# Last heads routed directly, fewer barriers between phases, later bias waits and paired fills in a four-phase block kernel

### What is the reference?

```
x = x + layernorm(front(layernorm(x)))           # conv gates, decay scan, projection
u = layernorm(x)
q, k, v = split(u @ w_qkv)
o = softmax(causal(q @ k.T / 4)) @ v             # 16 heads of 16
h = layernorm(u + o @ w_o, g1, b1)
pick the 2 best of 8 experts from softmax(h @ wg), weights scaled to sum 1
h1 = gelu(h @ w1[e] + bb1[e]);  y = h1 @ w2[e] + bb2[e]
x = x + layernorm(layernorm(h + sum of weighted y, g2, b2))
```

### What was edited?

- The semaphores of attention, experts and final are kept by one owner and cleared once at the very end. The front's are cleared by GpSimd within the attention phase, behind its setup. So each seam has one barrier.
- For the last chunk, 12 of the 16 heads are read from DRAM in 24 transfers during the last unit, and the last unit's 4 heads go in 12 transfers from one place of on-chip memory (SBUF) to another. The reciprocal, the multiply and the split of that chunk are done in two halves of 256 queries, and each half of the projection waits for its own half only. The statistics of a half follow its sum directly.
- The expert phase waits for its two biases where they are first used: the first GELU for one, the first result for the other.
- The constant is written as single-precision elements that hold two half-precision ones, and the fills of chunks 2 to 7 are done between units, one before the second unit of chunks 0 to 5.

```diff
-            send_o(UNITS - 1)
-            for b in range(2):
-                sp.wait_ge(o_sent[b], 16 * GROUP * UNITS // 2)
-            rows_early(EARLY)
+            first_heads()
+            last_heads()
+            sp.wait_ge(routed[EARLY % 2], LATE_INS)
...
+            def first_heads():
+                b, heads = EARLY % 2, HEADS - GROUP
+                sp.wait_ge(s["proj"], 2 * (EARLY - 1))
+                sp.wait_ge(s["oN"], EARLY - 1)
+                for u in range(UNITS - 4, UNITS - 1):
+                    sp.wait_ge(o_sent[u % 2], 16 * GROUP * (u // 2 + 1))
+                for d in range(HD // DH):
+                    at = slice(d * HEADS, d * HEADS + heads)
+                    for k in range(DH):
+                        sp.dma_start(oT[at, b, k], oT_d[EARLY, k * (HD // DH) + d, 0:heads]).then_inc(routed[b], 16)
+                    sp.dma_start(rz[at, b], oT_d[EARLY, HD, 0:heads]).then_inc(routed[b], 16)
+            def last_heads():
+                b, u = EARLY % 2, UNITS - 1
+                sp.wait_ge(s["o"], UNITS)
+                for g in range(GROUP):
+                    at = slice(HEADS - GROUP + g, P, HEADS)
+                    z_row = osb[g * VW + HD:g * VW + HD + 1, u % 2, :]
+                    sp.dma_start(rz[at, b], z_row.unsqueeze(1).broadcast_to([1, HD // DH, CHUNK])).then_inc(routed[b], 16)
+                    for k in range(DH):
+                        row = g * VW + k * (HD // DH)
+                        sp.dma_start(oT[at, b, k], osb[row:row + HD // DH, u % 2, :]).then_inc(routed[b], 16)
...
-                pool.memset(Kt[:, :, q * CHUNK:(q + 1) * CHUNK], ONE).then_inc(s["ones"], 1)
+                pool.memset(Kt[:, :, q * CHUNK:(q + 1) * CHUNK].bitcast(F32), TWO_ONES).then_inc(s["ones"], 1)
...
-            for q in range(2, CHUNKS):
-                ones(q)
+            for x in spent.sems:
+                pool.sem_clear(x)
...
+                if g == 1 and q + 2 < CHUNKS:
+                    ones(q + 2)
                 causal(u)
...
+            def late(j):
+                b, n, at = EARLY % 2, EARLY + j, slice(j * CHUNK // 2, (j + 1) * CHUNK // 2)
+                dve.wait_ge(routed[b], LATE_INS)
+                dve.reciprocal(rz[:, b, at], rz[:, b, at]).then_inc(s["recip"], 1)
...
-            act.wait_ge(s["consts"], 32)      # expert phase, ScalarE
-            dve.wait_ge(s["consts"], 32)      # expert phase, VectorE
+                if isinstance(t, int) and t == 0:
+                    act.wait_ge(s["bias1"], 16)      # in gelu
+                if isinstance(t, int) and t == 0:
+                    dve.wait_ge(s["bias2"], 16)      # in result
...
-        m.clear()                             # at the end of each of the four phases
```

More of the change, by code:

```diff
@@ L1 @@
+import struct
 from contextlib import ExitStack
@@ L59, with __init__ @@
 class Memory:
-    def __init__(self, nc, ctx, tag):
+    def __init__(self, nc, ctx, tag, root=None):
         self.nc, self.ctx, self.tag, self.sems = nc, ctx, tag, []
+        self.root = root or self
     def sb(self, name, shape, dt=F32):
@@ L71, in sem @@
     def sem(self, name):
-        self.sems.append(self.ctx.enter_context(self.nc.semaphore(f"{self.tag}_{name}")))
-        return self.sems[-1]
+        root = self.root
+        root.sems.append(root.ctx.enter_context(self.nc.semaphore(f"{self.tag}_{name}")))
+        return root.sems[-1]
     def clear(self):
@@ L93, in slab_of, with front_phase @@
     return W[k][:, :, e * n:(e + 1) * n, :]
-def front_phase(nc, queued, ident, x_in, gate_w, gate_b, cand_w, cand_b, log_decay, out_wT, out_b, norm_w, w_qkv,
+def front_phase(nc, root, queued, ident, x_in, gate_w, gate_b, cand_w, cand_b, log_decay, out_wT, out_b, norm_w, w_qkv,
                 x1_d, u2_d, qk_d, v_d):
     with ExitStack() as ctx:
-        m = Memory(nc, ctx, "f")
+        m = Memory(nc, ctx, "f", root)
         X = m.sb("X", [P, TILES, D])
@@ L542 @@
 ONE = 16384.0
+TWO_ONES = struct.unpack("f", struct.pack("2e", ONE, ONE))[0]
 VW = 32
@@ L635, in walk @@
     yield "out", UNITS - 1
[L636 to L639, removed]
+    for j in range(2):
+        yield "late", j
+        yield "project", (EARLY, j)
     for what in ("moments", "deviation", "affine", "turnh", "gate", "choose", "count", "place"):
@@ L642, in walk, with attention_phase @@
     yield "table", EARLY
-def attention_phase(nc, queued, ident, rt, raw, W, weight, expert_of, expert_f, row_of, u2_d, w_o, g1, b1, wg, qk_d, v_d,
+def attention_phase(nc, root, spent, queued, ident, rt, raw, W, weight, expert_of, expert_f, row_of, u2_d, w_o, g1, b1, wg, qk_d, v_d,
                     oT_d, rz_d, places_d, w1, w2, wt_d):
@@ L660, in attention_phase @@
     with ExitStack() as ctx:
-        m = Memory(nc, ctx, "a")
+        m = Memory(nc, ctx, "a", root)
         half = raw.shape[1] // 2
@@ L744, in attention_phase @@
         INS = 16 * (DH + 1)
+        LATE_INS = INS * (EARLY // 2) + 16 * (DH + 1) * (HD // DH + GROUP)
         C1, C2 = 11, 6
@@ L826, in rows_early @@
                 ge(sp, s["oN"], c - 1)
[L827 to L831, removed]
+                sp.wait_ge(s["rz_out"], 16 * (c + 1))
+                sp.dma_start(rz[:, b], rz_d[c].partition_broadcast(HD // DH)).then_inc(routed[b], 16)
+            def first_heads():
[19 more added lines that the diff above has]
+                        sp.dma_start(oT[at, b, k], osb[row:row + HD // DH, u % 2, :]).then_inc(routed[b], 16)
             def u2_early(c):
@@ L1101, in norm @@
                 dve.wait_ge(routed[b], INS * (c // 2 + 1))
-                ge(dve, s["recip"], int(c == EARLY))
                 dve.tensor_tensor(oT[:, b], oT[:, b], rz[:, b].unsqueeze(1).broadcast_to([P, DH, CHUNK]), ALU.mult)\
@@ L1109, in norm @@
                 dve.tensor_tensor(oS[:, 1], oT[:, b], oS[:, 0], ALU.subtract).then_inc(s["oL"], 1)
-            def reciprocal(c):
-                dve.wait_ge(routed[c % 2], INS * (c // 2 + 1))
-                dve.reciprocal(rz[:, c % 2], rz[:, c % 2]).then_inc(s["recip"], 1)
+            def late(j):
+                b, n, at = EARLY % 2, EARLY + j, slice(j * CHUNK // 2, (j + 1) * CHUNK // 2)
+                dve.wait_ge(routed[b], LATE_INS)
+                dve.reciprocal(rz[:, b, at], rz[:, b, at]).then_inc(s["recip"], 1)
+                dve.wait_ge(s["recip"], j + 1)
+                dve.tensor_tensor(oT[:, b, :, at], oT[:, b, :, at],
+                                  rz[:, b, at].unsqueeze(1).broadcast_to([P, DH, CHUNK // 2]), ALU.mult)\
+                   .then_inc(s["oN"], 1)
+                dve.wait_ge(s["oN"], n + 1)
+                dve.wait_ge(s["proj"], 2 * EARLY)
+                dve.tensor_copy(oS[:, 0, :, at], oT[:, b, :, at]).then_inc(s["oH"], 1)
+                dve.wait_ge(s["oH"], n + 1)
+                dve.tensor_tensor(oS[:, 1, :, at], oT[:, b, :, at], oS[:, 0, :, at], ALU.subtract).then_inc(s["oL"], 1)
             def moments(c):
@@ L1121, in moments @@
                     dve.scalar_tensor_tensor(two, Y[j], 1 / W_SCALE, two, ALU.mult, ALU.add).then_inc(s["a"], 1)
[L1122 to L1125, removed]
+                    dve.wait_ge(s["a"], 2 * c + (j + 1))
+                    for t in (2 * j, 2 * j + 1):
+                        dve.bn_stats(st[:, t], u2[:, b, t]).then_inc(s["st"], 1)
                 pause(dve, s["st"], TPC * (c + 1), s["passed"])
@@ L1227, in _ @@
                     norm(which)
-                elif what == "reciprocal":
-                    reciprocal(which)
+                elif what == "late":
+                    late(which)
                 elif what == "table":
@@ L1317, in project @@
             def project(c, j):
-                pe.wait_ge(s["oL"], c + 1)
+                pe.wait_ge(s["oL"], c + 1 + (j if c == EARLY else 0))
                 if c == 0:
@@ L1386, in attention_phase, with expert_phase @@
         body.close()
-        m.clear()
-def expert_phase(nc, queued, ident, rt, W, places_d, bb1, bb2, expert_of, expert_f, row_of, ys_d):
+def expert_phase(nc, root, queued, ident, rt, W, places_d, bb1, bb2, expert_of, expert_f, row_of, ys_d):
     AHEAD = 4
@@ L1400, in expert_phase @@
     with ExitStack() as ctx:
-        m = Memory(nc, ctx, "e")
+        m = Memory(nc, ctx, "e", root)
         bias1 = rt["tri"][:, :].bitcast(F32)
@@ L1416, in expert_phase @@
         s = {n: m.sem(n) for n in (
-            "consts x0 x1 second token slot tr xh xl up gelu gh gl down y").split()}
+            "bias1 bias2 x0 x1 second token slot tr xh xl up gelu gh gl down y").split()}
         x_in = (s["x0"], s["x1"])
@@ L1450, in load @@
                 if isinstance(t, int) and t == 1:
-                    sp.dma_start(bias1, bb1).then_inc(s["consts"], 16)
-                    sp.dma_start(bias2[:, :, :], bb2.partition_broadcast(P)).then_inc(s["consts"], 16)
+                    sp.dma_start(bias1, bb1).then_inc(s["bias1"], 16)
```

(19 more changed lines are left out.)

### What does the profiler show before the change?

The page is one execution under the profiler, slowest core; times in us unless marked ns, Lnnn a source line. Parts: engine busy times, 40 slices in busy tenths (PEclk is TensorE's granted clock), DMA queues, the critical chain, the costliest instruction groups (busy, mean ns, idle before and its releaser), DMA issues. The chain is left out here.

```text
span 2571.8 us, 51133 instructions
## 1 busy us (share of the span) xinstructions
PE 2154.0 (84%) x19173; PEld 963.6 (37%) x19174; DVE 1892.2 (74%) x2512; ACT 1469.3 (57%) x2047; POOL 657.3 (26%) x753
## 2 busy tenths in 40 slices
PE   3888746989999999999999999999885499999930
PEld 2444421222222222222222222222342399999820
DVE  7776524788889988998999999998774344444456
ACT  1344322567677777777777777888673233333335
POOL 4000015125535234222220000000054233333313
PEclk9899876799899999999999999999886699999965
DMA  2022234342523322411130000002154411111162
GB/s 86 28 72 83 83 84 78 55 102 100 127 99 120 83 71 90 103 62 61 50 78 29 28 17 28 1 29 69 53 180 172 162 50 49 49 49 49 39 203 76
DMA packets 103773, 196.03 MB, mean 76 GB/s; under 512 B 11552, under 2 KB 71456, under 8 KB 101408
## 3 DMA queue, kind: packets, MB, share of 16 engines
q1 hardware_dynamic: 79120, 99.64, 14.4%
q0 software_dynamic: 24464, 93.78, 10.6%
HBM read 91.67 MB, written 101.58 MB: 75 GB/s over the span
## 5 line engine op out<-in xcount | busy, mean ns | idle before, releaser
L1020 ACT ACTIVATE raw<-a_R 128x1024 f32<-128x1024 f32 (+3 forms) x1152 | 1090.2, 953 | 407.1 <-PE a_R L1266 380.2
L1083 DVE TENSOR_REDUCE a_mx<-a_R 128x2 f32<-128x1024 f32 (+1 forms) x1024 | 1188.9, 1204 | 155.7 <-PE a_R L1282 64.9
L1311 PE MATMUL a_O<-raw 128*17 128x256 f32 (+4 forms) x8960 | 702.6, 386 | 26.9 <-ACT raw L1020 17.9
L1282 PE MATMUL a_R<-raw,a_Q 48*128 48x512 f16 (+3 forms) x2304 | 439.3, 378 | 96.3 <-DMA raw<-v_d 30.5
L1266 PE MATMUL a_R<-a_Q,raw 49*128 49x512 f16 (+3 forms) x2304 | 440.7, 379 | 22.7 <-DVE a_mx L1083 16.3
L926 POOL TENSOR_SCALAR_AFFINE_SELECT raw<-raw 128x256 f32<-128x256 f32 x256 | 103.9, 406 | 1051.6 <-ACT raw L1020 1050.2
L1266 PEld LDWEIGHTS a_R<-a_Q,raw 49*128 49x128 f16 x2304 | 111.5, 93 | 497.4 <-issue 244.3
L1499 ACT ACTIVATE e_g<-e_H,k_tri 128x256 f32<-128x256 f32 x312 | 130.7, 470 | 265.1 <-PE e_H L1551 265.1
L1311 PEld LDWEIGHTS a_O<-raw 128*17 128x17 f32 x8960 | 152.3, 96 | 293.7 <-issue 227.5
L1282 PEld LDWEIGHTS a_R<-raw,a_Q 48*128 48x128 f16 x2304 | 112.0, 94 | 287.5 <-ACT raw L1020 163.1
L1551 PE MATMUL e_H<-e_xT,raw 128*128 128x256 f16 x1872 | 212.7, 274 | 6.1 <-DVE e_xT L1508 6.1
(11 more groups left out here) (219 smaller groups left out, 1677.3 us busy)
## 6 DMA issues: line engine op xcount, KB each, us to landing
places_d<-k_h POOLq DMA_DIRECT2D x45, 780.0 KB, 7.2
k_h<-in_w POOLq DMA_DIRECT2D x16, 1024.0 KB, 6.3
wt_d<-a_parts POOLq DMA_DIRECT2D x16, 1024.0 KB, 4.5
raw<-wt_d SPq DMA_DIRECT2D x16, 1024.0 KB, 16.6
e_x<-places_d SPq DMA_DIRECT2D x39, 260.0 KB, 2.8
qk_d<-f_parts SPq DMA_DIRECT2D x8, 1024.0 KB, 5.4
a_Q<-qk_d SPq DMA_DIRECT2D x48, 128.0 KB, 5.0
raw<-qk_d SPq DMA_DIRECT2D x48, 128.0 KB, 9.5
```

The lines of the kernel that those rows point to most:

```text
L1020: act.activation(Pt[:, n % P_SLOTS, :, c0:], R[:, 2 * slot:2 * slot + 2, c0:], ACT.Exp, scale=HD ** -0.5 / (QK_SCALE * QK_SCALE)).then_inc ...
L1083: dve.tensor_reduce(row.rearrange("p (b a t) -> p b a t", b=2, a=2)[:, :, pr, t], R[:, 2 * slot:2 * slot + 2, 0:width], AX.X, ALU.max).the ...
L1282: mm = pe.matmul(R[:, 2 * slot + b, at:at + width], queries(q)[rows, pair, t * P:(t + 1) * P], Kt[rows, pair, kk * CHUNK:kk * CHUNK + widt ...
L1311: mm = pe.matmul(O[h * VW:h * VW + HD + 1, cols], V[:, kk * TPC + j, g * GROUP + h, :], Pt[:, (2 * step + h // 2) % P_SLOTS, h % 2, cols], ...
```

### What were the times without the change?

| | before |
|---|---|
| median of 3 runs | 2569.83 us (2565.74 to 2580.21) |
| profiled execution | 2574.22 us, span 2571.8 us |
| TensorE busy | 2154.0 us (84%) |
| VectorE busy | 1892.2 us (74%) |
| ScalarE busy | 1469.3 us (57%) |
| GpSimd busy | 657.3 us (26%) |
| front's barrier to the end of its clear | 369.6 to 373.2 us |
| first exponent of attention | 419.55 us |
| last exponent of attention | 1958.70 us |
| last routing result on VectorE | 2011.66 us |
| attention's barrier to the end of its clear | 2018.6 to 2022.9 us |
| first expert matmul (L1551) | 2035.74 us |
| experts' barrier to the end of its clear | 2468.4 to 2469.4 us |
| last two clears | 2569.3 to 2571.7 us |

### What was expected?

The kernel was taken as a chain of four phases, so savings at the seams, where engines idle, reach the end. Gains 5.4 + 7.5 + 0.5 + 5.5 less 1.5 made 17.4 us, so 2552.4 us, range 2544 to 2563.

### Did it help?

The kernel now needs 0.93% less time.

The changed kernel took 2549.05 us (median of 4, 2546.6 to 2552.06) against 2570.91 us (2565.74 to 2580.21) for the kernel before on the same chip. The ratio is 0.9907, with a 95% interval of 0.989 to 0.9925: some 22 us less. The profiled executions have spans of 2547.7 and 2571.8 us, 24.1 us apart.

The account below looks back on a forecast made before the run.

Parts of the forecast that it names:

- issue price: Tail of attention: each of the twelve direct transfers was taken to cost about 0.45 us to issue.
- landing time: Tail of attention: the direct transfers were taken to need 3 to 8 us to land.
- The first seam: Front's last work to first score maximum: clear of about 3.6 us moved beside loads, first fill halved to 1.75 us; gain 5.4 us.
- The tail of attention: Last outputs to first projection: direct transfers and working in halves together gain 7.5 us.
- The direct transfers: Tail of attention: twelve transfers replace the wait for the store, so the reciprocal begins at 1970 to 1974; gain 2 to 7 us.
- The halves: Tail of attention: the first projection starts after about 3.4 us, not 6.7 us; gain 3 us.
- The clears: Phase ends beyond the front's: 4.3 and 1.0 us won, about 5.2 us lost at the end; net gain 0.5 us with barriers.
- The biases: Start of the experts: ScalarE no longer waits for the bias after the transposed tokens are ready; gain 5.5 us.
- The fills between the units: Attention units: six fills, some 10.5 us of GpSimd time, most of it idle; charge 1.5 us.

### Why was the prediction right?

The forecast was 2552.4 us with a range of 2544 to 2563 us, and 2549.05 us were measured, faster by 0.9% where 0.7% were forecast. That the number came so close is in part luck: two effects that the sum lacked, 7.1 us won and 4.1 us lost, left only 3.0 us between them, and inside the tail of attention an issue price set too low and a landing time set too high pulled in opposite directions.

The main cause is that work left the seams, where the engines had almost nothing else to do. Of the 24.1 us between the two traces, 21.2 lie there. Three parts carry it, each shown by a run that undid it alone in the changed kernel:

- With the front's clear alone back in a block of its own, the kernel took 2559.11 us, ratio 0.9935 against 0.9898 to 0.9907 for the changed kernel. Counted from the front's last store to the end of the span its trace is 10.0 us longer. Of these, 4.5 lie between the front's last store and the first exponent (54.36 against 49.82 us), 5.4 in the attention units behind it, by a way that stays open. This is the largest part.
- With the last chunk through DRAM and in one piece, it took 2556.47 us, ratio 0.9926; the routing of that chunk then ended 50.6 us after the last unit, not 42.2 us, and the trace was 7.2 us longer from the front's last store on.
- With both biases awaited early, it took 2554.3 us, ratio 0.9919; from the first token load to the first expert matmul it was 10.50 us, not 5.52 us.

The last two were measured on a chip on which the kernel before took 2576.02 us. Their ratios have intervals that overlap that of the changed kernel, so the size of each part is read from the traces.

Step by step:

- **The first seam**: 5.4 us were forecast, from a clear of 3.6 us and a first fill halved from 3.5 to 1.75 us. From the front's last store to the first exponent the time fell from 56.01 to 49.82 us, by 6.2 us. The fill's size held: it took 1.82 us, and restoring the old fills cost 2.0 us here. The clear was put too low, since restoring it cost 4.5 us. The Trainium skill, in "VectorE: DVE Perf Modes", section "Zero memsets can be issued as uint32 (trn2)", says of VectorE that a memset takes one cycle per element whatever its type. GpSimd's fills bear out a price per element here: 3.50 us for 4096 half-precision elements, 1.82 us for 2048 of single precision.
- **The tail of attention**: 7.5 us were forecast and 9.0 us measured, from the end of the last unit to the last routing result (51.24 to 42.21 us). The direct transfers gave 6.5 us (forecast 2 to 7), but not by the terms of the forecast. Twelve issues at 0.45 us each were forecast, 5.4 us, and they took 7.4 us, 0.6 us each; 3 to 8 us of landing were forecast, and the reciprocal started 1.7 us after the last of them was issued. The Trainium skill, in "DMA: Bandwidth & Descriptors", section "Anatomy of one DMA — SWDGE (gpsimd) path", gives a fixed cost of about 2.0 us for a transfer on GpSimd's path; no run here sent these transfers that way, and the 1.7 us are those of the queue SP. The halves gave 3.0 us at the first projection, as forecast, and 0.5 us of that were lost behind it, where TensorE waited 0.83 us for the second half.
- **The clears**: +0.5 us were forecast beyond the front's. Measured were 4.0 us at attention's end and 1.1 us at the experts' end, less 5.4 us at the end of the span: -0.3 us. Merging the later clears is worth nothing; putting the front's beside other work is worth much. With all clears put back behind their phases the span was 2555.2 us, and with the front's alone put back it was 2555.2 us too (medians 2561.46 and 2559.11 us, ratios 0.9955 and 0.9935 with overlapping intervals).
- **The biases**: 5.5 us were forecast, 6.2 us measured from the first token load to the first expert matmul. With both biases awaited early again, 5.0 us of that came back.
- **The fills between the units**: a charge of 1.5 us was forecast. From the first exponent to the end of the 31st unit the time was 1411.7 to 1412.5 us with them and 1410.25 us with all fills at the start in half precision, so 1.4 to 2.2 us. This eats the 2.0 us of the shorter first fill: with the old fills the kernel took 2547.17 us, ratio 0.9903 against 0.9907. TensorE's waits for GpSimd are the same 3.5 us either way, so the charge has the right size without a shown mechanism.

What the forecast lacked:

- **The statistics between the two sums had no term of their own.** The edit, which puts two of the four layer norm statistics of a chunk between its two sums, acts on all eight chunks. In the first seven the projections run beside the last unit's scores, and the second sum frees the score buffer that TensorE's transposes wait for. Two statistics ahead of it delay that by 0.75 us (two rows of VectorE's timeline), and the last unit grew from 121.25 to 125.36 us. With the old order for chunks 0 to 6 it took 121.13 us and the kernel 2544.12 us, 3.9 us less than the changed kernel beside it.
- **The attention units up to the 31st got 7.1 us shorter** (1419.62 to 1412.49 us, from the first exponent), though no work left them. In two profiles of the kernel before the stretch took 1419.6 and 1419.5 us, in two with the front's clear in its own block 1417.2 and 1417.9 us, in six without 1410.3 to 1412.5 us. TensorE's busy time for the same matmuls fell by 6.3 of the 7.1 us (1329.54 to 1323.26 us), and it was at the lower of its two clock levels, 1.2 GHz, for 122.6 us of the stretch before and for 111.6 us after. The time went with the place of the front's clear in all ten profiles, but each is of one execution, and ten executions of the kernel before alone spread over 12 us. By which mechanism the clear's place could act is open. The remaining 2 us between the kernel before and the kernels with the front's clear in its own block were not traced to a part of the change.

### What carries over to other kernels?

Where a long kernel is made of phases, list the stretches between the phases' barriers and what each waits for; semaphore clears, first fills and constants that are awaited together cost their full length there, and moving them beside other work needs no faster instruction. Moving such a cost to another empty seam gains nothing.

An edit made for the last iteration but written for all of them has to be priced in all of them: here at most 0.75 us of statistics, taken off the end once, cost 4.1 us over the seven chunks that run beside other work. Before an instruction is put ahead of another, ask which buffer the other was about to free.

### What did the runs show of the hardware?

- The granted clock of TensorE differed between kernels that differ only in where 51 semaphores were cleared, far from its own work: over the same 13445 matmuls it was at 1.2 GHz for 120.8 us where the front's clear had a block of its own, and for 110.8 and 111.6 us in the two profiles of the changed kernel. A stretch of 63 to 75 us whose mean is 0.97 or 0.98 of 2.4 GHz takes 1.2 to 1.3 us longer. Which stretches these are repeated within 0.06 us in the two profiles of the kernel before, but not in those of the changed kernel, where single stretches differ by up to 2.5 us.
- A clear costs about 67 ns from one to the next when nothing else runs: the 116 at the end took 7.8 us, and the front's 51 in a block of their own 3.7 us with what the block adds:

```profile
L86 POOLq EVENT_SEMAPHORE_RANGE_CLEAR  x116: 37/38/43, 2539.6 to 2547.3; - x116
```

The row (the changed kernel once more, the line of the clear: count, nanoseconds min/median/max, first and last start) has 38 ns for one, but their starts are 7.7 us apart over 116 of them, 67 ns each: the recorded time of the instruction is little more than half of its price.
- Twelve small transfers from on-chip memory to on-chip memory cost about 0.6 us each to issue, and only 1.7 us passed from the last issue to the use of its data, while the kernel before, after issuing the store of the same outputs to DRAM, waited 8.0 us for it.
